# One ring of seven PSUM banks, q and k in one tile by half, and new orders of work for a cross-attention and two-layer kernel

## The edit

Three things are changed. The PSUM ring of the layers has seven banks in place of six, and v's products ("values"), which had a bank of their own, take their turns in it; "down" keeps its own. The tiles of q and k (high and low parts) become one tile sorted by the half that a job uses (even jobs the first, odd jobs the second), followed by `probs`; `bv` moves; the waits for the memory of the cross-attention follow that. The lists of all engines and `SEAM` are made anew. The lists of TensorE are shown whole, those of the other engines are cut.

```diff
 LAYER = {
-    "PE": [("scores", 3, 2), ("scores", 3, 3), ("hidden", 1, 4), ("hidden", 1, 5), ("down", 1, 0), ("turn_y", 4, 0),
-        ("turn_probs", 3, 0), ("down", 1, 1), ("turn_probs", 3, 1), ("turn_probs", 3, 2), ("down", 1, 2),
-        ("turn_probs", 3, 3), ("project", 4, 0), ("project", 4, 1), ("down", 1, 3), ("project", 4, 2), ("down", 1, 4),
-        ("turn_probs", 3, 4), ("turn_h", 2, 0), ("project", 4, 3), ("down", 1, 5), ("project", 4, 4), ("values", 3, 0),
-        ("values", 3, 1), ("turn_probs", 3, 5), ("turn_probs", 3, 6), ("project", 4, 5), ("hidden", 2, 0), ("hidden", 2, 1),
-        ("turn_probs", 3, 7), ("hidden", 2, 2), ("values", 3, 2), ("values", 3, 3), ("turn_qk", 4, 0), ("turn_qk", 4, 1),
-        ("turn_qk", 4, 2), ("turn_qk", 4, 3), ("hidden", 2, 3), ("scores", 4, 0), ("output", 3, 0), ("output", 3, 1),
-        ("scores", 4, 1)],
+    "PE": [("hidden", -2, 1), ("project", 1, 5), ("turn_probs", 0, 4), ("values", 0, 0), ("values", 0, 1),
+        ("hidden", -2, 2), ("turn_probs", 0, 5), ("turn_probs", 0, 6), ("turn_probs", 0, 7), ("hidden", -2, 3),
+        ("values", 0, 2), ("values", 0, 3), ("turn_qk", 1, 0), ("hidden", -2, 4), ("turn_qk", 1, 1), ("hidden", -2, 5),
+        ("turn_qk", 1, 2), ("turn_qk", 1, 3), ("output", 0, 0), ("output", 0, 1), ("scores", 1, 0), ("scores", 1, 1),
+        ("scores", 1, 2), ("scores", 1, 3), ("turn_h", -1, 0), ("down", -2, 0), ("down", -2, 1), ("turn_y", 2, 0),
+        ("down", -2, 2), ("down", -2, 3), ("turn_probs", 1, 0), ("down", -2, 4), ("turn_probs", 1, 1), ("project", 2, 0),
+        ("down", -2, 5), ("project", 2, 1), ("project", 2, 2), ("turn_probs", 1, 2), ("turn_probs", 1, 3),
+        ("project", 2, 3), ("project", 2, 4), ("hidden", -1, 0)],
...
-SEAM = {'PE': (193, 1, 5, 1), 'ACT': (100, 1), 'DVE': (150, 1, 2, 2), 'POOL': (44, 1, 2, 1)}
+SEAM = {'PE': (197, 1, 3), 'ACT': (102, 1, 1, 1, 1), 'DVE': (150, 1, 3), 'POOL': (46, 1, 1)}
...
-LAYER_RINGS = dict.fromkeys(("turn_y", "project", "turn_qk", "scores", "turn_probs", "output", "turn_h", "hidden"), (0, 1, 2, 3, 4, 5)) | {"values": (6,), "down": (7,)}
+LAYER_RINGS = dict.fromkeys(("turn_y", "project", "turn_qk", "scores", "turn_probs", "values", "output", "turn_h", "hidden"), (0, 1, 2, 3, 4, 5, 6)) | {"down": (7,)}
...
-        "values": [full("values", last, 0)],
+        "values": [full("values", last, 0), v_ready.of(last, 0)],
...
+    qk = sb("qk", [P, 2, 4, HP, N], F32R)
+    probs = sb("probs", [P, H, PAIRS_OF_TILES * P], F32)
...
-    q = [sb("q" + s, [P, 2, HP, N], F32R) for s in ("hi", "lo")]
-    k = [sb("k" + s, [P, 2, HP, N], F32R) for s in ("hi", "lo")]
-    probs = sb("probs", [P, H, PAIRS_OF_TILES * P], F32)
...
+    q, k = [[qk[:, :, 2 * i + s] for s in range(2)] for i in range(2)]
...
-                if j == 0 and g == 0:
-                    wait_freed(act, "scores")
+                if g == 0 and j < 2:
+                    wait_freed(act, ("values", "scores")[j])
...
-                if j == 0 and g == 0:
-                    wait_freed(dve, "scores")
+                if g == 0 and j < 2:
+                    wait_freed(dve, ("values", "scores")[j])
```

More of the change, by code:

```diff
@@ L269 @@
[L269 to L292, removed]
@@ L293 @@
-    "SP": [("load_x1", -1, 0), ("load_y", 3, 0), ("fetch_wo", 1, 0), ("store_out", -1, 0), ("shift", 1, 0),
-        ("fetch_w2", 0, 0), ("store_y", 0, 0)],
+    "PE": [("hidden", -2, 1), ("project", 1, 5), ("turn_probs", 0, 4), ("values", 0, 0), ("values", 0, 1),
[6 more added lines that the diff above has]
+        ("project", 2, 3), ("project", 2, 4), ("hidden", -1, 0)],
@@ new lines @@
+    "ACT": [("exp", 2, 4), ("new_high", -1, 4), ("high_z", 0, 0), ("exp", 2, 5), ("square", 3, 0), ("new_high", 1, 3),
+        ("copy_turned", 2, 0), ("copy_turned", 2, 1), ("exp", 2, 6), ("square", 3, 1), ("exp", 2, 7), ("copy_turned", 2, 2),
+        ("copy_v", 3, 0), ("square", 3, 2), ("copy_turned", 2, 3), ("square", 3, 3), ("gelu", 0, 0), ("gelu", 0, 1),
+        ("copy_v", 3, 1), ("fetch_qkv", 3, 0), ("high_u", 0, 0), ("copy_turned", 2, 4), ("high_o", 2, 0),
+        ("copy_turned", 2, 5), ("high_u", 0, 1), ("gelu", 0, 2), ("copy_turned", 2, 6), ("copy_turned", 2, 7),
+        ("new_high", -1, 5), ("high_o", 2, 1), ("gelu", 0, 3), ("high_qk", 3, 0), ("high_u", 0, 2), ("high_u", 0, 3),
+        ("gelu", 0, 4), ("high_qk", 3, 1), ("gelu", 0, 5), ("fetch_w1", 0, 0), ("new_high", 3, 0), ("high_qk", 3, 2),
+        ("high_u", 0, 4), ("gelu_table", -2, 0), ("high_qk", 3, 3), ("new_high", 3, 1), ("exp_table", 4, 0),
+        ("high_u", 0, 5), ("exp", 3, 0), ("new_high", 3, 2), ("exp", 3, 1), ("exp", 3, 2), ("high_y", 4, 0), ("exp", 3, 3)],
@@ new lines @@
+    "DVE": [("sum_squares", 3, 0), ("floor", 3, 0), ("rotate", 3, 0), ("invert", 2, 6), ("sum_squares", 3, 1),
+        ("add_k", 3, 0), ("floor", 3, 1), ("invert", 2, 7), ("rotate", 3, 1), ("sum_squares", 3, 2), ("floor", 3, 2),
+        ("rotate", 3, 2), ("gate_up", 0, 0), ("sum_squares", 3, 3), ("add_k", 3, 1), ("rotate", 3, 3), ("gate_up", 0, 1),
+        ("stats", 1, 0), ("low_o", 2, 0), ("gate_up", 0, 2), ("floor", 3, 3), ("low_o", 2, 1), ("gate_up", 0, 3),
+        ("low_qk", 3, 0), ("norm", 1, 0), ("gate_up", 0, 4), ("low_qk", 3, 1), ("gate_up", 0, 5), ("low_qk", 3, 2),
+        ("low_qk", 3, 3), ("add_y", 2, 0), ("max", 3, 0), ("max", 3, 1), ("max", 3, 2), ("invert", 3, 0), ("max", 3, 3),
+        ("invert", 3, 1), ("max", 3, 4), ("max", 3, 5), ("invert", 3, 2), ("low_y", 4, 0), ("invert", 3, 3), ("max", 3, 6),
+        ("scale_z", 1, 0), ("invert", 3, 4), ("max", 3, 7), ("low_z", 1, 0), ("add_down", 0, 0), ("invert", 3, 5)],
@@ new lines @@
+    "POOL": [("new_low", 0, 1), ("divide", 0, 0), ("divide", 0, 1), ("add_bias", -2, 0), ("new_low", 0, 2),
+        ("divide", 0, 2), ("divide", 0, 3), ("divide", 0, 4), ("new_low", -1, 3), ("new_low", -3, 4), ("add_x1", -3, 0),
+        ("divide", 0, 5), ("power", 1, 0), ("divide", 0, 6), ("power", 1, 1), ("add_q", 1, 0), ("scale_k", 1, 0),
+        ("divide", 0, 7), ("power", 1, 2), ("low_u", -2, 0), ("add_q", 1, 1), ("low_u", -2, 1), ("scale_k", 1, 1),
+        ("root", -1, 0), ("low_u", -2, 2), ("low_u", -2, 3), ("power", 1, 3), ("new_low", -3, 5), ("low_u", -2, 4),
+        ("new_low", 1, 0), ("low_u", -2, 5)],
@@ L295 @@
+    "SP": [("store_y", -2, 0), ("shift", 0, 0), ("fetch_w2", -2, 0), ("store_out", -2, 0), ("load_y", 3, 0),
+        ("load_x1", -1, 0), ("fetch_wo", 1, 0)],
 }
-SEAM = {'PE': (193, 1, 5, 1), 'ACT': (100, 1), 'DVE': (150, 1, 2, 2), 'POOL': (44, 1, 2, 1)}
+SEAM = {'PE': (197, 1, 3), 'ACT': (102, 1, 1, 1, 1), 'DVE': (150, 1, 3), 'POOL': (46, 1, 1)}
 def samples(engine):
@@ L425, in cross_attention @@
     wv = [sb("wv" + s, [P, KD, D], F32R) for s in ("hi", "lo")]
+    bv = sb("bv", [P, D], F32)
     khi = sb("khi", [P, 2, GROUPS, N], F32R)
@@ L444, in cross_attention @@
     low_bias = sb("low_bias", [P, GROUPS], F32)
-    bv = sb("bv", [P, D], F32)
     mhalf = sb("mhalf", [P, T], F32)
```

## The program it belongs to

```python
x = x + xattn(layernorm(x), ctx, ctx)          # 16 heads of 16
x = x + ffn(layernorm(x))                      # two layers, as follows
def _layer(x, wqkv, qs, ksc, wo, lg, lb, w1, b1, w2, b2):
    h = shift_token(x)
    q, k, v = split(h @ wqkv)                  # 8 heads of 64
    q = l2norm(q) * qs
    k = l2norm(k) * ksc
    q, k = rotary_xpos(q, k)
    o = local_attention(q, k, v)               # a window of 128 and the one before it
    x = x + o @ wo
    h = layernorm(shift_token(x)) * lg + lb
    a, g = split(h @ w1 + b1)                  # 2 x 682
    return x + (a * gelu(g)) @ w2 + b2
```

## Baseline

| what | before |
|---|---|
| time, median of 3 runs (lowest to highest) | 802.21 us (799.98 to 802.88) |
| time of the profiled execution | 801.52 us |
| its span in the profile | 799.7 us |
| mean granted TensorE clock, share of full | 0.984 |
| TensorE matmuls busy | 754.5 us (94%) |
| VectorE busy | 608.6 us (76%) |
| ScalarE busy | 582.7 us (73%) |
| GpSimd busy | 535.2 us (67%) |

### Its profile

How to read it: one execution, slowest core, us unless ns; L and a number is a source line. 1 busy time by engine, 2 the same in 40 slices (tenths; PEclk the granted TensorE clock), 3 DMA queues, 4 the chain that set the end, 5 groups by cost and what they waited for, 6 DMA issues and landing times.

```text
span 799.7 us, 19590 instructions
## 1 busy us (share of the span) xinstructions
PE 754.5 (94%) x7024; PEld 657.5 (82%) x7024; DVE 608.6 (76%) x1735; ACT 582.7 (73%) x1405; POOL 535.2 (67%) x700
## 2 busy tenths in 40 slices
PE   4999999997688999999999999998999999999977
PEld 4877777775566989898988989897988989898867
DVE  4788888873878787878878786788888787778632
ACT  4366777776377788787878888796977788787842
POOL 4126555554785785858668886869787786968534
PEclk9899999999899999999999999999999999999998
DMA  4044333220000001010001302031101101010111
GB/s 142 15 90 121 93 107 112 76 68 28 27 1 27 21 8 41 14 29 14 28 15 28 119 2 67 14 98 49 42 1 54 34 22 54 2 54 14 28 40 39
DMA packets 46511, 36.79 MB, mean 46 GB/s; under 512 B 11420, under 2 KB 43856, under 8 KB 46416
## 3 DMA queue, kind: packets, MB, share of 16 engines
q1 hardware_dynamic: 43696, 31.80, 13.8%
q10 hardware_dynamic: 2720, 3.76, 1.4%
HBM read 22.96 MB, written 8.39 MB: 39 GB/s over the span
## 4 chain that ended last, share of the span: by engine, by line
PE 77%; DVE 9%; ACT 5%; POOL 4%; issue 2%; DMA 1%; SPq 1%; POOLq 0%; DVEq 0%; ACTq 0%
PE ps L1220 15%; PE ps L1144 13%; PE ps L600 6%; PE ps L1231 6%; PE ps L1203 6%; PE ps L1191 5%; PE ps L1169 5%; DVE x_nm L917 4%; PE ps L1178 4%; PE ps L1156 4%; PE ps L645 3%; PE ps L685 3%; PE ps L669 3%; PE ps L1123 1%; ACT l_probs L1291 1%
## 5 line engine op out<-in xcount | busy, mean ns | idle before, releaser
L1350 POOL TENSOR_TENSOR l_probs<-l_probs,l_share 128x128 f32<-128x128 f32 (+1 forms) x256 | 123.8, 510 | 67.8 <-DVE l_share L1445 67.8
L1291 ACT ACTIVATE l_probs<-l_probs,l_nm 128x128 f32<-128x128 f32 (+1 forms) x256 | 113.3, 444 | 19.2 <-DVE l_nm L1440 19.1
L1369 POOL TENSOR_TENSOR l_ulo<-l_uf,l_uhi 128x256 fp32r<-128x256 f32 x96 | 72.5, 756 | 54.3 <-ACT l_uhi L1319 54.3
L1335 POOL TENSOR_TENSOR l_rnorm<-l_ssq,r_mhalf 128x8 f32<-128x8 f32 x64 | 104.7, 1644 | 2.9 <-DVE l_ssq L1416 1.4
L1440 DVE CUSTOM_DVE_ANT_0 l_probs<-ps,r_mask,l_rnorm 128x128 f32<-128x128 f32 (+1 forms) x256 | 92.8, 409 | 5.0 <-PE ps L1169 3.9
L1488 DVE SCALAR_TENSOR_TENSOR l_uf<-ps,r_b,l_gate 128x256 f32<-128x256 f32 x96 | 46.2, 482 | 56.6 <-ACT l_gate L1312 38.8
L917 DVE TENSOR_REDUCE x_nm<-ps 128x2 f32<-128x512 f32 x128 | 79.9, 683 | 10.8 <-PE ps L645 9.3
L1220 PE MATMUL ps<-l_zThi,r_w1hi 128*128 128x256 f32 x352 | 76.2, 299 | 4.2 <-POOL r_w1lo L210 2.8
L1220 PE MATMUL ps<-l_zTlo,r_w1hi 128*128 128x256 f32 x352 | 71.3, 284 | 0.0
L1220 PE MATMUL ps<-l_zThi,r_w1lo 128*128 128x256 f32 x352 | 71.3, 284 | 0.0
L762 ACT ACTIVATE x_probs<-ps 128x512 f32<-128x512 f32 x128 | 66.0, 606 | 6.7 <-PE ps L672 5.7
(11 more groups left out here) (165 smaller groups left out, 2383.2 us busy)
## 6 DMA issues: line engine op xcount, KB each, us to landing
r_yn<-y SPq DMA_DIRECT2D x16, 256.0 KB, 2.8
r_w_landing<-in_w SPq DMA_DIRECT2D x4, 640.0 KB, 5.1
x_xin<-in_x SPq DMA_DIRECT2D x8, 256.0 KB, 2.8
x_cin<-in_ctx SPq DMA_DIRECT2D x8, 256.0 KB, 3.2
x_xres<-in_x SPq DMA_DIRECT2D x8, 256.0 KB, 3.9
x<-x_x SPq DMA_DIRECT2D x8, 256.0 KB, 5.2
y<-x_y SPq DMA_DIRECT2D x8, 256.0 KB, 2.2
l_h<-l_y SPq DMA_DIRECT2D x16, 128.0 KB, 2.8
```

Source lines behind the costliest of these rows:

```text
L1291: last = act.activation(probs[:, g, at], probs[:, g, at], ACT.Exp, scale=-1.0, bias=nm[:, b, g, t:t + 1], accum_out=total[:, b, g, t:t + 1])
L1335: pool.tensor_tensor(rnorm[:, b, t, c], ssq[:, b, t, c], mhalf[:, :], ALU.pow).then_inc(norm_ready.sem, 1)
L1350: last = pool.tensor_tensor(p, p, share[:, b, g, t:t + 1].to_broadcast([P, (t + 1) * P]), ALU.mult)
L1369: pool.tensor_tensor(u[1][0:r, g], uf[0:r, g % 2], u[0][0:r, g].bitcast(F32), ALU.subtract).then_inc(u_lo.sem, 1)
```

## A guess before measuring

The prediction took TensorE as the limit in the layers (177.22 of 180 us worked, at full clock). From 802.2 us it took 3 for changes of kind and 6 for the end, added 2 at the seam: about 795 us, range 788 to 804.

## On the chip

New time over old: 0.9857, so faster.

The changed kernel takes 790.83 us (median; 789.23 to 792.75), the kernel before, run beside it, 802.55 us: a ratio of 0.9857, 95% interval 0.9834 to 0.9879. The profiled executions have spans of 788.9 and 799.7 us, 10.8 us apart.

The account below looks back on a forecast made before the run.

Parts of the forecast that it names:

- The changes of kind: In TensorE's list: 29 runs of one kind per job become 27, about 0.09 us per change; about 3 us gained over 16 jobs.
- The end: After the last output, a whole hidden and two downs of earlier jobs fill TensorE's waits; 6 of 8 us gained.
- The start: At the seam, the deeper order runs one more job's attention before any hidden or down can fill waits; 2 us lost.
- The slow outcome: Eight successive score tiles share seven banks with v's products: TensorE waits 0.9 us per job, about 811 us; chance of slower 0.13.
- the ring "can't buy much": In the layers, the new bank ring gains little, as TensorE is already nearly always busy and matrix work is unchanged; no size.
- The memory of q and k: In the layers, returning q's and k's memory earlier gains little, as TensorE is the limit; no size given.

## Review

### Why the prediction was right, and where it was not

The time, forecast as 795 us in 788 to 804 us, was 790.83 us. The main cause, with its number: TensorE, which waits for hardly anything inside a job in either kernel, now does a job's unchanged products in 34.92 us in place of 35.4 us, because the new order lets the pieces of its list meet at cheaper places, and the seventh bank lets that order run without a wait. With the seven banks alone the kernel before stayed at 35.4 us a job and 803.97 us; with the new order on the six old banks it took 806.88 us. Over the 12 jobs from the third output to the fifteenth that is 429.84 against 424.14 us, 5.7 of the 10.8 us between the two profiled spans. Nearly all the rest is the end, 4.9 us by the two traces, of which some part is luck with the clock, as said below. ScalarE also spends less, 537.9 in place of 582.7 us busy, as the new lists need 28 table loads in place of 62; but the new order on six banks has the same 28 and took 806.88 us, so that alone is not the cause. The sum came near by terms that each missed, and in part that is luck: the middle gave 5.7 us where 3 were forecast, the end 4.9 where it was 6, and the loss of 2 us forecast at the start did not show in the time.

*The changes of kind, forecast as 3 us.* The direction held, but the forecast was about half of what came, and the way of counting failed. The forecast took 29 runs of one kind against 27, at 0.09 us each, as if every change cost the same. The traces say otherwise. Six products of project (those that make q, k and v) between two pieces of down (the feed-forward's second product; hidden is its first) take 1.40 us, but 1.47 to 1.48 us after transposes; six of down take 0.71 us between two projects and 0.80 us after transposes; a first piece of 12 scores products takes 0.88 us where its share of the 2.94 us for 48 is 0.74 us. So the count says little, and which kinds meet says more: scores in one piece saves 0.22 us a job, turn_qk (the transposes of q and k) in three pieces 0.15 us, project 0.14 us, output 0.06 us, while down, which now follows transposes three times in place of two, and turn_probs lost 0.13 us. The first of these was tried: with scores cut again in the new order, scores took 3.14 in place of 2.94 us. The turn_qk part was half seen in a run that joined two of its three pieces (1.64 us against 1.57 us). The others are read from the traces and were not tried alone, and for output the neighbours can't be all of it: put back between two pieces of scores it took 2.94 us, not the 3.06 us that it took there before.

*The end, forecast as 6 us.* By the two traces it gave 4.9 us. That a down would lie over the wait for the low part was right (1.45 us gone), and the full clock came back for the last hidden (10.07 to 7.75 us). What failed is that a whole hidden and two downs would also fill the wait for the last normalised rows: it only fell from 4.26 to 3.14 us. The chain of waits shows why: down of the job two before the last now comes after the last output, and the shift of the last job (the DMAs that start its way to the normalised rows) waits for what follows that down, add_down and add_x1, until 758.4 us. The very work that was to fill the wait lengthened the chain: from the first products of the last output to the last turn_h it is 18.5 us, before 13.1 us. With the old order put back at the end alone the kernel took 794.28 us, 3.5 us more, so the end's share is real; that run brought back a wait of 1.42 us for the normalised rows and one of 1.74 us for their low part, but hardly the low clock (the last hidden took 8.01 us). Nor does the new order secure the full clock: in three runs that keep its end (the new order on six banks, and the two with scores cut) the wait for the normalised rows was 3.15 or 3.16 us, almost as long as the 3.14 us here, and yet the granted clock fell behind it, so that down took 5.8 to 5.9 us in place of 4.4. The profiled execution of the new kernel was spared these 1.4 to 1.5 us by luck; how often an execution is spared is not known.

*The start, forecast as 2 us lost.* The first output starts at the same time (241.51 and 241.55 us). Behind it, up to 330 us, TensorE waited 3.4 us in place of 2.1 us, 1.3 us more, which fits the deeper order but was not tried; but a wait of 1.29 us for the last probabilities, at 752 us before, is gone, and all waits between the first and the last output sum to 6.2 us in both kernels.

*The slow outcome, about 811 us, from 0.9 us of waiting for banks in each job.* It did not happen with seven banks, but it is just what six do: with the old banks under the new order the eighth score tile waits until VectorE has read the second, in place of the first, most jobs take 35.7 to 35.8 us, and the kernel took 806.88 us. So the forecast that the ring "can't buy much" was right only for the ring by itself (803.97 us in the kernel before, 35.4 us per job). As the condition for the new order it is worth 16 us (806.88 against 790.83 us). The forecast did not see this because it priced the parts of the change one by one.

*The memory of q and k, forecast as worth little.* The start shows no gain from it. In a job it can matter little: scores in the same pieces (36 products in 2.26 us, 12 in 0.88 us) takes the same time with the old tiles and the new one. Only output differs: 16 of its products in a row take 1.92 us in each of three kernels with separate tiles, whatever stands ahead of them, and 1.81 to 1.89 us in kernels with the one tile. So the 0.06 us of output may come from the tile; it was not tried alone.

### What to carry to other kernels

When an engine is already full, compare the time from one job's landmark to the next, stage by stage, between traces: busy shares don't show a denser order. Price a change of order by which pieces meet and by what each piece covers, not by the number of changes: output in front of scores covered 0.76 us of each job, time that TensorE spent waiting for VectorE's low part of q and k as soon as output was moved behind the first piece of scores (1.56 us in place of 0.80 us from the last transposes to what follows). An order, the banks under it and the lists of the other engines are one thing: against the kernel before, the ring alone gained nothing, the order without the ring lost 4.5 us, and one stage joined under the old lists lost 46 us.

### What the runs showed of the hardware

A short wait that returns in each job can cost more in clock than in waiting. With scores joined under the old lists TensorE waited 1.43 us in a job; ahead of the wait its scores products started 0.06 us apart on average, behind it 0.11 us. The same wait stood in jobs of different lengths: 37.35 us where the granted clock stayed at 1.00 (the job from 468.36 us), 38.43 us where it was 0.96 (from 429.93 us) and 39.97 us where it was 0.91 (from 351.57 us). Against 35.4 us without the wait that is 2.0 us for the wait and the slow start behind it, and up to 2.6 us more for the clock. Waits of 0.35 us (the new order on six banks) and 0.52 us (scores cut) once in a job left the granted clock at 1.00 in the window of 320 to 420 us. A single wait of 3.14 us at the end of the new kernel was followed by full speed (36 products of down in 4.4 us), while waits of 3.15 and 3.16 us there in three other runs were followed by the lower clock (5.8 to 5.9 us). The Trainium skill, page "TensorE: Matmul & The Clock Gate", section "A second HAM failure mode: psum-queue depth-cycling", tells of a kernel in which cycling through PSUM banks made TensorE idle briefly between groups, often enough for its clock to swing between its two levels. The run with scores joined agrees, with a granted clock of 0.93 over 100 us; its job at 1.00 and the runs with the shorter waits, at 1.00, show that not every such wait does it.

The order of transposes has a price too: 16 transposes of q and k in a row took 1.72 us, 1.64 us in pieces of 4 and 12, and 1.57 us in pieces of 4, 4 and 8, with hidden between the pieces. Why was not tried.
